# Maxima of head 0 issued once, with repeated 128-row matmuls between their blocks

## The chip, the cores and the metric

## What is computed

A small network on `x` of shape (4, 2048, 256): a layer norm, then an attention with 16 heads of width 16 and a feed-forward part with quantised weights, added to `x`; a second layer norm with a linear attention and a second feed-forward part. The change lies in the first attention:

```
q = xn @ Wq;  latent = (xn @ (Wk + Wv)) @ W_down;  k = latent @ W_up_k;  v = latent @ W_up_v
scores = (q_h @ k_h.T) / 16 * exp(-0.0001 * |i - j|)     # per head, 2048 x 2048
attn = softmax(scores);  out = (attn @ v_h) ... @ Wo
```

A softmax needs the largest score of each query. The kernel computes the scores twice: once queries by keys, only for these maxima, and once keys by queries, for the exponentials and the product with the values.

## The kernel before, in words

The four batches run one after the other, each through eight stages with a meeting of all engines between them. The projection stage (`proj_tensor` and its counterparts on the other engines) makes queries, keys and values and, at its end, the maxima of head 0 and of the first three query blocks of head 1; the heads stage makes everything else of the attention and keeps the maxima of later heads running ahead.

Queries and keys are made in 16 pieces of 128 rows by 512 columns (`queries_or_keys`, fp32). VectorE scales each piece by two decay rows (`decayed`, line 679, two instructions a piece, semaphore `f_ready`), ScalarE and GpSimd split the results into two fp16 parts, and SyncE stores them to DRAM (`qk_rows`, line 721) and loads them back in the layout of the heads (lines 1004 and 1005, semaphore `opnd_loaded`). The first twelve pieces and half of the values (`values_of`, line 619) come first. Then TensorE waits for the operands of head 0. The other four pieces (line 601) and the other half of the values are put between the maxima: a piece of keys after the query blocks 1, 3, 5 and 7, values after 2, 4, 6 and 8. VectorE's L679 for such a piece follows the reductions of the next query block.

The maxima: 16 query blocks of 128 queries (`qb`), for each four chunks of 512 keys (`c`). `maxima_tensor` writes one chunk into a PSUM bank: 48 contraction rows (16 dimensions in three fp16 products), with one matmul left of the diagonal (line 810) and one right of it (line 813), 512 columns in all. Even chunks have their operands on partitions 0 to 47, odd chunks on 64 to 111. In this stage each chunk is issued twice (`times=2`), with the same result. VectorE reduces each bank to one maximum a query (line 828, semaphore `mx_read`). Three banks, 4 to 6, are used in turn: `bank_free` lets a chunk start when the third chunk before it has been read. After 16 blocks VectorE gathers head 0's maxima (line 831), TensorE turns them (`turn_tensor`, line 822) and VectorE scales them (line 836).

Each engine takes its instructions in the order of the code. `again` (line 529) issues matmuls of a constant 128-row weight tile with 512 columns, fp16, into a bank that nobody reads; the norm stage has 30 of them at its start and one after each tile (line 533). Bank 3 (`ps[:, 3]`) holds the pieces 11 and 15 of the projection, bank 0 holds piece 12; the heads stage writes banks 0 to 3 with scores.

Of the kernel before, what the change touches and what calls it, by code (L numbers as in the profile page):

```python
# [9 lines left out]
P = 128  # L10
NT = S // P
KT = D // P
CH = 512
# [50 lines left out]
def bank_of(*use):  # L64
    return 4 + PLACE[use] % RING
# [9 lines left out]
def program(nc, x_d, wq0_d, wk0_d, wv0_d, wo0_d, wdn_d, wuk_d, wuv_d, wg_d, wu_d, wd_d,  # L75
# [7 lines left out]
    with ctx:  # L83
# [3 lines left out]
        def sem(name):  # L87
            return ctx.enter_context(nc.semaphore(name))
# [84 lines left out]
        def settle(eng):  # L173

            eng.sem_inc(settled, 1)
# [352 lines left out]
        def again(bank, times, cols=CH):  # L529

            for _ in range(times):
                nc.tensor.matmul(ps[:, bank, 0:cols], wfc[:, 0, 0:P], wfc[:, 1, 0:cols], start=True, stop=True)
# [41 lines left out]
        f_ready, high_ready, low_vector, low_pool = (sem(n) for n in ("f_ready", "high_ready", "low_vector", "low_pool"))  # L575
# [3 lines left out]
        NP = 2 * len(QK)  # L579
        HALF = len(QK) // 2  # L580
        LATER = HALF + 4
        AFTER = {2 * j + 1: LATER + j for j in range(len(QK) - LATER)}
        LOWS = HALF + 2 * HALF

        def qk_bank(i):
            return ps[:, 4 + i % 4 if i < HALF else i % 4, :]

        def proj_tensor(pe, b):
            def queries_or_keys(i):
                kind, m, c = QK[i]  # L590
                if i >= 4 and not HALF <= i < HALF + 4:
                    pe.wait_ge(f_ready, b * NP + (2 * (i - 4) + 2))
                cols = slice(c * CH, (c + 1) * CH)
                if kind == 0:
                    for k in range(KT):
                        last = nc.tensor.matmul(qk_bank(i), wq0[:, k, m * P:(m + 1) * P],
                                                xnT[:, k, cols], start=(k == 0), stop=(k == KT - 1))
                else:
                    if i < HALF:
                        pe.wait_ge(lat_done, b * NC + (c + 1))  # L600
                    last = nc.tensor.matmul(qk_bank(i), wuk[:, m * P:(m + 1) * P], latT[0:DL, cols],
                                            start=True, stop=True)
                last.then_inc(qk_ready, 1)

            def latent(c):
                for k in range(KT):
                    last = nc.tensor.matmul(ps[0:DL, c, :], wlat[:, k, :], xnT[:, k, c * CH:(c + 1) * CH],
                                            start=(k == 0), stop=(k == KT - 1))
                last.then_inc(lat_ready, 1)

            def values_of(pair):

                if pair:
                    pe.wait_ge(v_done, b * (NT // 2) + pair)
                else:
                    pe.wait_ge(f_ready, b * NP + 2 * HALF)
                for u in range(2):
                    t = 2 * pair + u
                    last = nc.tensor.matmul(ps[:, 7, u * D:(u + 1) * D], latT[0:DL, t * P:(t + 1) * P], wuv[:],
                                            start=True, stop=True)  # L620
                last.then_inc(v_ready, 1)

            for i in range(NC):
                queries_or_keys(i)
            for c in range(NC):
                latent(c)
            for i in range(NC, HALF):
                queries_or_keys(i)
            for i in range(HALF, LATER):
                queries_or_keys(i)  # L630
                values_of(i - HALF)
            pe.wait_ge(opnd_loaded[0], (set_uses(b, 0) + 1) * LOADS_A_HEAD)
            for qb in range(NT):
                for c in range(NC):
                    maxima_tensor(pe, b, 0, qb, c, 2)
                if qb in AFTER:
                    queries_or_keys(AFTER[qb])
                if qb - 1 in AFTER:
                    values_of(AFTER[qb - 1] - HALF)
            pe.wait_ge(opnd_loaded[1], (set_uses(b, 1) + 1) * LOADS_A_HEAD)  # L640
            for qb in range(AHEAD):
                for c in range(NC):
                    maxima_tensor(pe, b, 1, qb, c, 2)
                if qb == 0:
                    turn_tensor(pe, b, 0)

# [66 lines left out]
        def store_parts(sp, b, i):  # L713
# [3 lines left out]
            if i < HALF:  # L717
                sp.wait_ge(low_vector, b * HALF + (i + 1))
                settle(sp)
            sp.wait_ge(low_pool, b * LOWS + (i + 1 if i < HALF else 2 * i - HALF + 2))  # L720
            sp.dma_start(qk_rows[kind, rows, :, :, cols].rearrange("p a s n -> p (a s) n"),
# [54 lines left out]
        QF, QR, KF, KR = range(4)  # L776
# [3 lines left out]
        def rows_of(t, chunk, cols, n=ROWS):  # L780

            base = TILE * (chunk % 2)
            return t[base:base + n, cols]

        def set_uses(b, h):

            j = h % SETS
            return b * (-(-(H - j) // SETS)) + h // SETS

        def bank_free(pe, b, use):  # L790

            if PLACE[use] < RING:
                return
            before = USES[PLACE[use] - RING]
            if before[0] == "diagonal":
                _, h, g, _ = before
                pe.wait_ge(pd_ready, (b * H + h) * (NT // 4) + (g + 1 + 1))
            else:
                pe.wait_ge(mx_read, b * TAKES + TAKEN[before])

        def maxima_tensor(pe, b, h, qb, c, times=1):

            use = ("maxima", h, qb, c)
            s = sets[h % SETS]
            bank_free(pe, b, use)
            edge = min(max(P * (qb + 1) - c * CH, 0), CH)
            bank = ps[:, bank_of(*use), :]
            for _ in range(times):
                if edge:
                    last = nc.tensor.matmul(bank[:, 0:edge], rows_of(s[QF], c, slice(P * qb, P * (qb + 1))),  # L810
                                            rows_of(s[KR], c, slice(c * CH, c * CH + edge)), start=True, stop=True)
                if edge < CH:
                    last = nc.tensor.matmul(bank[:, edge:CH], rows_of(s[QR], c, slice(P * qb, P * (qb + 1))),  # L813
                                            rows_of(s[KF], c, slice(c * CH + edge, (c + 1) * CH)), start=True, stop=True)
            last.then_inc(mx_ready, 1)

        def turn_tensor(pe, b, h):

            use = ("turn", h, 0, 0)
            bank_free(pe, b, use)  # L820
            pe.wait_ge(mxh_ready, b * H + (h + 1))
            nc.tensor.transpose(ps[0:NT, bank_of(*use), 0:P], mxall[:, h, :], ident[:]).then_inc(mx_ready, 1)
# [1012 lines left out]
        @block.tensor  # L1835
        def _(pe):
            pe.sem_inc(xt_ready, 2)
            pe.sem_inc(pv_done, 2)
            pe.sem_inc(tq_ready, 2)
            pe.sem_inc(ht_ready, 2)  # L1840
            pe.sem_inc(y_ready, 2)
            setup_tensor(pe)
            meet(pe, 0)
            settle(pe)
            with pe.Fori(0, B) as b:
                M = b * STAGES + 1
                norm_tensor(pe, b * 2)
                meet(pe, M)
                proj_tensor(pe, b)
                meet(pe, M + 1)  # L1850
                heads_tensor(pe, b)
                verdict_tensor(pe, b)
                meet(pe, M + 2)
                clipped(pe, b, clipped_tensor)
                meet(pe, M + 3)
                ffn0_tensor(pe, b)
                meet(pe, M + 4)
                norm_tensor(pe, b * 2 + 1)
                meet(pe, M + 5)
                ctx_tensor(pe, b)  # L1860
                meet(pe, M + 6)
                ffn1_tensor(pe, b)
                meet(pe, M + 7)
# [122 lines left out]
```

## Time and profile before

| | |
|---|---|
| median of 3 runs | 4781.99 us (4781.81 to 4786.44) |
| the profiled execution's own time | 4785.72 us |
| its span, first to last instruction | 4783.9 us |
| TensorE busy | 4225.4 us (88%) |
| VectorE busy | 3849.2 us (80%) |
| mean granted TensorE clock | 0.945 |

An engine's busy time counts its instructions from start to modelled end; matmuls overlap, so a TensorE that is busy all the time can still run at half clock. The view of stretches gives busy time and number of instructions of each engine in a stretch, and the granted clock there (PEclk). In the view in order of time, a row is a group of like instructions one after the other: start, time from the first's start to the last's end, engine, line, operation, shapes and count; in brackets, how long the engine was idle before and what released it. PE is TensorE's matmuls, PEld its weight loads, DVE VectorE. A matmul's modelled end lies some 0.17 us past the time at which the next may start.

### The profile page before, as it was taken

What the parts mean: (1) busy time and instruction counts of PE and PEld (TensorE: products, weight loads), DVE (VectorE), ACT (ScalarE), POOL (GpSimd) and SP (SyncE); (2) the same over time, 40 slices, a digit from 0 to 9 for tenths busy, and PEclk for the clock granted to TensorE, in tenths of its full rate; (3) what the DMA queues carried; (4) which work ended last, traced back from release to release, by engine and by line L of the source; (5) the groups of instructions that cost most, each with busy time, mean ns of one, the idle gap of its engine ahead of it and who ended that gap; (6) DMA issues with size and microseconds to landing.
All of it is one profiled execution on the core that took longest, in us unless ns stands there. A gap on an engine that the chain in (4) does not pass through costs nothing.

```text
span 4783.9 us, 93382 instructions
## 1 busy us (share of the span) xinstructions
PE 4225.4 (88%) x26214; PEld 1786.4 (37%) x26214; DVE 3849.2 (80%) x6782; ACT 2757.1 (58%) x3778; POOL 1866.2 (39%) x2912
## 2 busy tenths in 40 slices
PE   2899999798899999978889999988898999997988
PEld 1322222365532222245543222225564222222656
DVE  6699999484689999867559999958665999994946
ACT  1388888423438888832344888872243688886224
POOL 0244444451034444443113444445402344444530
PEclk8699999899979999999997999999997899998999
DMA  2412221100132222010033222201003322220000
GB/s 94 111 36 44 48 48 35 43 0 2 66 99 48 48 48 48 22 40 0 11 102 69 48 48 46 45 13 38 0 21 109 61 44 44 48 48 31 15 1 19
DMA packets 107189, 208.16 MB, mean 44 GB/s; under 512 B 21776, under 2 KB 76960, under 8 KB 93904
## 3 DMA queue, kind: packets, MB, share of 16 engines
q1 hardware_dynamic: 106704, 202.26, 17.9%
q8 instruction: 235, 3.85, 0.4%
q14 instruction: 250, 2.05, 0.2%
HBM read 141.90 MB, written 59.24 MB: 42 GB/s over the span
## 4 chain that ended last, share of the span: by engine, by line
DVE 37%; PE 36%; issue 17%; POOL 2%; DVEq 2%; DMA 2%; ACT 2%; SPq 1%; POOLq 0%; ACTq 0%; PEldq 0%
DVE arena L828 22%; PE ps L874 8%; PE ps L813 5%; PE ps L810 5%; PE ps L1647 2%; PE ps L1618 2%; DVE arena L234 2%; DVE arena L225 2%; DVE arena L235 1%; PE ps L1493 1%; PE ps L1511 1%; DVE arena L241 1%; PE ps L1502 1%; DVE arena L242 1%; PE ps L1651 1%
## 5 line engine op out<-in xcount | busy, mean ns | idle before, releaser
L828 DVE TENSOR_REDUCE arena<-ps 128x1 f32<-128x512 f32 x4096 | 2550.5, 683 | 105.2 <-PE ps L813 55.8
L956 ACT ACTIVATE arena<-ps 128x1024 f32<-128x1024 f32 x2048 | 1982.3, 1023 | 384.0 <-PE ps L857 223.1
L874 PE MATMUL ps<-arena 128*32 128x512 f32 x8192 | 1097.9, 608 | 11.4 <-POOL arena L988 11.0
L810 PE MATMUL ps<-arena 48*128 48x512 f16 (+3 forms) x2732 | 917.8, 376 | 81.9 <-DMA arena<-qk_rows 17.3
L813 PE MATMUL ps<-arena 48*128 48x512 f16 (+3 forms) x2496 | 866.4, 381 | 43.2
L986 POOL TENSOR_TENSOR arena<-arena,mask 128x128 f32<-128x128 f32 x1024 | 466.8, 456 | 1101.2 <-ACT arena L956 1089.0
L813 PEld LDWEIGHTS ps<-arena 48*128 48x128 f16 x2496 | 233.9, 98 | 875.0 <-DVE arena L828 812.7
L857 PE MATMUL ps<-arena 49*128 49x512 f16 (+3 forms) x2304 | 539.5, 345 | 16.0 <-ACT arena L956 14.1
L861 PE MATMUL ps<-arena 49*128 49x512 f16 (+3 forms) x2560 | 530.4, 350 | 1.5 <-ACT arena L956 1.5
L988 POOL TENSOR_TENSOR arena<-arena 128x128 f32<-128x128 f32 x1024 | 464.2, 453 | 80.3
L810 PEld LDWEIGHTS ps<-arena 48*128 48x128 f16 x2732 | 242.5, 97 | 665.4 <-DVE arena L828 608.9
L669 POOL TENSOR_TENSOR arena<-arena 128x512 f16<-128x512 f32 x72 | 88.8, 1242 | 797.1 <-ACT arena L650 797.1
L980 POOL TENSOR_TENSOR arena<-arena,mask 128x512 f32<-128x512 f32 x256 | 327.0, 1277 | 139.6 <-ACT arena L948 108.3
L1361 PE MATMUL ps<-wgu,arena 128*128 128x352 f32 x1024 | 330.0, 477 | 8.6 <-DVE arena L1319 6.4
L1418 ACT ACTIVATE arena<-ps 128x704 f32<-128x704 f32 x64 | 48.5, 757 | 458.5 <-PE ps L1361 458.5
L874 PEld LDWEIGHTS ps<-arena 128*32 128x32 f32 x8192 | 161.5, 108 | 246.9 <-issue 154.3
L1361 PEld LDWEIGHTS ps<-wgu,arena 128*128 128x128 f32 x1024 | 194.6, 195 | 129.2 <-issue 29.2
L246 POOL TENSOR_TENSOR arena<-arena 128x704 f32<-128x704 f32 (+1 forms) x128 | 150.3, 1174 | 222.2 <-DVE arena L242 217.1
L861 PEld LDWEIGHTS ps<-arena 49*128 49x128 f16 x2560 | 169.0, 94 | 100.4 <-ACT arena L956 43.3
L857 PEld LDWEIGHTS ps<-arena 49*128 49x128 f16 x2304 | 164.0, 94 | 105.5 <-ACT arena L956 82.2
L1384 PE MATMUL ps<-wdt,arena 128*128 128x256 f32 (+1 forms) x768 | 198.9, 402 | 0.6
L948 ACT ACTIVATE arena<-ps 128x512 f32<-128x512 f32 x256 | 152.8, 597 | 75.3 <-PE ps L845 75.3
(206 smaller groups left out, 4675.6 us busy)
## 6 DMA issues: line engine op xcount, KB each, us to landing
arena<-qk_rows SPq DMA_DIRECT2D x256, 256.0 KB, 5.9
qk_rows<-arena SPq DMA_DIRECT2D x64, 512.0 KB, 3.3
arena<-qk_rows SPq DMA_DIRECT2D x256, 128.0 KB, 6.3
nd_dram<-osb SPq DMA_DIRECT2D x256, 64.0 KB
X<-in_L_attn_x SPq DMA_DIRECT2D x16, 512.0 KB, 4.0
arena<-in_decay SPq DMA_DIRECT2D x4, 2048.0 KB, 7.7
arena<-inv_dram SPq DMA_DIRECT2D x32, 256.0 KB
arena<-nd_dram SPq DMA_DIRECT2D x16, 512.0 KB
```

The lines of the kernel that those rows point to most:

```text
L810: last = nc.tensor.matmul(bank[:, 0:edge], rows_of(s[QF], c, slice(P * qb, P * (qb + 1))), rows_of(s[KR], c, slice(c * CH, c * CH + edge)) ...
L813: last = nc.tensor.matmul(bank[:, edge:CH], rows_of(s[QR], c, slice(P * qb, P * (qb + 1))), rows_of(s[KF], c, slice(c * CH + edge, (c + 1) ...
L828: nc.vector.tensor_reduce(mx4[:, h % 2, qb, c:c + 1], ps[:, bank_of(*use), :], AX, ALU.max).then_inc(mx_read, 1)
L857: last = nc.tensor.matmul(bank[:, 0:edge], rows_of(s[KF], c, keys, ROWS + 1), rows_of(s[QR], c, slice(q0, q0 + edge), ROWS + 1), start=Tru ...
L861: last = nc.tensor.matmul(bank[:, edge:CH], rows_of(s[KR], c, keys, ROWS + 1), rows_of(s[QF], c, slice(q0 + edge, q0 + CH), ROWS + 1), sta ...
L874: last = nc.tensor.matmul(ps[32 * c:32 * c + 32, 7, :], vst[h % SETS][:, kb, :], prob_of(h, kb)[:, c * CH:(c + 1) * CH], start=(kb == 0), ...
L956: nc.scalar.activation(prob_of(h, kb)[:, half * 2 * CH:(half + 1) * 2 * CH], ps[:, 2 * half:2 * half + 2, :].rearrange("p a n -> p (a n)") ...
L980: nc.gpsimd.tensor_tensor(pdiag[(kb // 4) % 2].rearrange("p (a n) -> p a n", a=4), pdiag[(kb // 4) % 2].rearrange("p (a n) -> p a n", a=4) ...
L986: nc.gpsimd.tensor_tensor(blk, blk, mask[:, 0, :], ALU.mult).then_inc(masked, 1)
L988: nc.gpsimd.tensor_tensor(blk, blk, pdiag[(kb // 4) % 2][:, (kb % 4) * P:(kb % 4 + 1) * P], ALU.add).then_inc(prob_fixed, 1)
L1361: last = nc.tensor.matmul(ps[:, 1 + w, 0:HF], xqT[:, u, k, :], wgu[:, k, w * HF:(w + 1) * HF], start=(k == 0), stop=(k == KT - 1))
L1384: last = nc.tensor.matmul(ps[:, 7, 0:D], hqT[0:n, u, m, :], wdt[0:n, m, :], start=False, stop=(m == MT0 - 1))
```

## The change

The second issue of each chunk goes. Two 128-row matmuls of `again` stand ahead of each query block, in the 16 blocks of head 0 and the three of head 1; they write bank 3 up to block 4 and bank 0 from block 5. Sixteen more stand before the wait for head 0's operands, behind a new wait for the decayed pieces that were read from bank 3; a second new wait, at block 5, does the same for bank 0.

```
         LOWS = HALF + 2 * HALF
+        AFTERWARDS = 5
...
+            pe.wait_ge(f_ready, b * NP + 2 * LATER)
+            again(3, 16)
             pe.wait_ge(opnd_loaded[0], (set_uses(b, 0) + 1) * LOADS_A_HEAD)
             for qb in range(NT):
+                if qb == AFTERWARDS:
+                    pe.wait_ge(f_ready, b * NP + 2 * LATER + 2)
+                again(0 if qb >= AFTERWARDS else 3, 2)
                 for c in range(NC):
-                    maxima_tensor(pe, b, 0, qb, c, 2)
+                    maxima_tensor(pe, b, 0, qb, c)
...
             for qb in range(AHEAD):
+                again(0, 2)
                 for c in range(NC):
-                    maxima_tensor(pe, b, 1, qb, c, 2)
+                    maxima_tensor(pe, b, 1, qb, c)
...
-        def maxima_tensor(pe, b, h, qb, c, times=1):
+        def maxima_tensor(pe, b, h, qb, c):
...
-            for _ in range(times):
-                if edge:
-                    last = nc.tensor.matmul(bank[:, 0:edge], ...)
-                if edge < CH:
-                    last = nc.tensor.matmul(bank[:, edge:CH], ...)
+            if edge:
+                last = nc.tensor.matmul(bank[:, 0:edge], ...)
+            if edge < CH:
+                last = nc.tensor.matmul(bank[:, edge:CH], ...)
             last.then_inc(mx_ready, 1)
```

## Rows read from the trace of the kernel before

**Rows 1.** The page's slices: granted TensorE clock in 40 equal slices, in tenths.

```profile
PEclk8699999899979999999997999999997899998999
```

**Rows 2.** Sums by stretch (columns as in the first line), maxima's first part, batches 0, 2.

```profile
core 0: us, PE busy (x) PEld busy (x) DVE busy (x) ACT busy (x) POOL busy (x), PEclk, DMA share, GB/s
172.60:194.50 21.90, 21.88 (x78) 9.49 (x79) 17.34 (x28) 3.42 (x6) 4.53 (x4) 0.50 0.28 99
...
2509.90:2531.80 21.90, 21.84 (x78) 9.44 (x79) 17.35 (x28) 3.42 (x6) 4.53 (x4) 0.50 0.28 98
```

**Rows 3.** The same sums, second part of the maxima (blocks 9 to 15), batch 2.

```profile
2543.80:2560.80 17.00, 17.00 (x68) 5.02 (x66) 17.00 (x28) 1.04 (x2) 2.27 (x2) 0.50 0.83 161
```

**Rows 4.** In order of time: one query block of the first part, batch 2.

```profile
2521.03 2.51 DVE L828 TENSOR_REDUCE arena<-ps 128x1 f32<-128x512 f32 x4
...
2521.77 0.13 PEld L813 LDWEIGHTS ps<-arena 48*128 48x128 f16 x2 [0.84 <-DVE arena L828]
...
2521.86 1.21 PE L601 MATMUL ps<-arena,wuk 64*128 64x512 f32 x1
...
2523.72 1.06 PE L810 MATMUL ps<-arena 48*128 48x512 f16 x2
...
2524.15 0.15 PEld L813 LDWEIGHTS ps<-arena 48*128 48x128 f16 x1 [0.28 <-issue]
2524.58 1.06 PE L813 MATMUL ps<-arena 48*128 48x512 f16 x2
...
2524.82 0.69 DVE L828 TENSOR_REDUCE arena<-ps 128x1 f32<-128x512 f32 x1 [1.28 <-PE ps L810]
```

**Rows 5.** In order of time, VectorE: end of the first part, second part, head 1.

```profile
2542.41 1.28 DVE L679 SCALAR_TENSOR_TENSOR arena<-ps,arena 128x512 f32<-128x512 f32 x2
2543.78 17.04 DVE L828 TENSOR_REDUCE arena<-ps 128x1 f32<-128x512 f32 x28
2560.86 0.22 DVE L831 TENSOR_REDUCE mxall<-arena 128x16 f32<-128x64 f32 x1
...
2564.07 4.93 DVE L828 TENSOR_REDUCE arena<-ps 128x1 f32<-128x512 f32 x8 [0.40 <-PE ps L813]
```

**Rows 6.** Groups by line, TensorE: 2451.2 to 2456.8 at 1.2, 2457.0 to 2460.4 at 2.4.

```profile
L533 PE MATMUL ps<-wfc 128*128 128x512 f16 x14 | 5.9, 614 | 9.3 <-issue 9.3
...
L533 PE MATMUL ps<-wfc 128*128 128x512 f16 x17 | 3.9, 382 | 0.0
```

**Rows 7.** In order of time, TensorE, head steps: at 1.2 GHz, then at 2.4.

```profile
2573.56 0.61 PE L813 MATMUL ps<-arena 48*128 48x512 f16 x2
2574.09 1.93 PE L874 MATMUL ps<-arena 128*32 128x512 f32 x8
...
2577.29 0.39 PE L813 MATMUL ps<-arena 48*128 48x512 f16 x1
2577.61 1.06 PE L874 MATMUL ps<-arena 128*32 128x512 f32 x8
2578.60 0.39 PE L813 MATMUL ps<-arena 48*128 48x512 f16 x1
```

**Rows 8.** Head steps, 2590 to 2640: the stretch's sums, then L874's group.

```profile
2590.00:2640.00 50.00, 47.21 (x367) 13.78 (x367) 49.06 (x81) 41.04 (x47) 24.44 (x46) 1.00 0.20 39
...
L874 PE MATMUL ps<-arena 128*32 128x512 f32 x160 | 21.3, 605 | 0.0
```

**Rows 9.** In order of time: chunks 0 and 3 of block 9, batch 2.

```profile
2543.78 2.51 DVE L828 TENSOR_REDUCE arena<-ps 128x1 f32<-128x512 f32 x4
...
2544.53 0.13 PEld L813 LDWEIGHTS ps<-arena 48*128 48x128 f16 x2 [0.41 <-DVE arena L828]
```

**Rows 10.** In order of time: wait for head 0's operands, batch 2, then batch 3.

```profile
2503.92 1.29 DVE L679 SCALAR_TENSOR_TENSOR arena<-ps,arena 128x512 f32<-128x512 f32 x2 [1.69 <-PE ps L596]
...
2509.96 0.28 PE L810 MATMUL ps<-arena 48*128 48x128 f16 x1 [5.02 <-DMA arena<-qk_rows]
...
3675.52 1.29 DVE L679 SCALAR_TENSOR_TENSOR arena<-ps,arena 128x512 f32<-128x512 f32 x2 [1.68 <-PE ps L596]
...
3678.31 0.23 PE L810 MATMUL ps<-arena 48*128 48x128 f16 x1 [1.77 <-DMA arena<-qk_rows]
```

More of the change, by code:

```diff
@@ L807, in maxima_tensor @@
             bank = ps[:, bank_of(*use), :]
-            for _ in range(times):
-                if edge:
-                    last = nc.tensor.matmul(bank[:, 0:edge], rows_of(s[QF], c, slice(P * qb, P * (qb + 1))),
-                                            rows_of(s[KR], c, slice(c * CH, c * CH + edge)), start=True, stop=True)
-                if edge < CH:
-                    last = nc.tensor.matmul(bank[:, edge:CH], rows_of(s[QR], c, slice(P * qb, P * (qb + 1))),
-                                            rows_of(s[KF], c, slice(c * CH + edge, (c + 1) * CH)), start=True, stop=True)
+            if edge:
+                last = nc.tensor.matmul(bank[:, 0:edge], rows_of(s[QF], c, slice(P * qb, P * (qb + 1))),
+                                        rows_of(s[KR], c, slice(c * CH, c * CH + edge)), start=True, stop=True)
+            if edge < CH:
+                last = nc.tensor.matmul(bank[:, edge:CH], rows_of(s[QR], c, slice(P * qb, P * (qb + 1))),
+                                        rows_of(s[KF], c, slice(c * CH + edge, (c + 1) * CH)), start=True, stop=True)
             last.then_inc(mx_ready, 1)
```

## The prediction

> **What bounds the kernel now.** I read the page's slices first: the row of the granted clock shows the full 2.4 GHz nearly everywhere, with a dip once per batch [rows 1]. The stretch sums then show that the edited stage is this dip. From the first maxima on TensorE stands at 0.50 (1.2 GHz) although it is busy 21.9 of 21.9 us; VectorE works 17.3 of them [rows 2]. In the second part, once the late projections are through, TensorE is still at 0.50 and busy all the time, but VectorE is full as well: 17.00 of 17.00 us [rows 3]. So the stage has two limits, and the duplicate matmuls don't hold the clock: 48-row work without a gap leaves it at 1.2 GHz.
>
> The first part, one query block at a time [rows 4]. VectorE starts the reduction of chunk 0 at 2521.03. Chunk 3 needs the bank that this frees: its weights load at 2521.77 (0.75 later). The projection of the keys queued behind starts at 2521.86, at 0.83; its two instructions (row group 0, fp32) hold that row group until 2523.72, 1.86 in all. Then chunk 0 of the next block is issued twice, 0.86, and 0.24 after its end VectorE can read. 0.83 + 1.86 + 0.86 + 0.24 = 3.79 us, the distance of the two reads of chunk 0 (2524.82 - 2521.03). VectorE needs 2.51 of it and idles 1.28. In every other block two L679 instructions of 0.68 fill that idle time, and a projection of values stands where the keys stood; the distance is the same. Eight such distances lead from block 1 to block 9.
>
> The second part: 28 reductions in 17.04 us, 0.61 each, so 2.43 us a block with no idle time [rows 5].
>
> **The change part by part.** 48-row matmuls on partitions 0 and 64 run side by side; a filler of L533 takes all 128 rows, so it waits for everything ahead of it, and everything behind it waits for it. It stands in the loop just found, between chunk 3 (with the keys or values) and the next block's chunk 0.
>
> *Price of a 512-column pass.* 14 fillers begin in the 5.56 us from 2451.24 to 2456.8: 0.43 us each at 1.2 GHz. 17 begin in 3.4 us once the clock is up: 0.21 [rows 6].
>
> *Price of the change of shape.* The trace has no filler next to a 48-row matmul. The nearest is the value product L874, 128 rows, next to the maxima. L813 at 2577.29 is through after 0.21, yet L874 starts only at 2577.61, 0.11 late; the eight (two rounds of four side by side, two passes each) are through 0.86 later, yet L813 starts after 0.99. At 1.2 GHz: L813 at 2573.56 plus 0.43 is 2573.99, L874 starts at 2574.09 [rows 7]. So 0.10 to 0.13 for each direction. The lower bound is nothing: maxima behind maxima follow without a gap (the L810 pair at 2523.72, L813 at 2524.58) [rows 4]. The upper bound is 0.15, one 48-row weight load at this clock laid open [rows 4]. I take 0.12, since L874 is the only 128-row neighbour. The Trainium skill has another rule ("TensorE: Matmul & The Clock Gate", Part 2, the step on LDWEIGHTS): the next weights load while the current matmul runs, into a background buffer, so the change of shape would cost nothing. By it the sum below would be +19 instead of +33; the rows at L874 speak against it.
>
> *Does the clock rise?* Everything hangs on this. Count rows fed per 512-column pass. Now a block of the second part is 8 x 48 = 384 in 2.43 us, 158 a microsecond, at 1.2 GHz. The head steps at 2.4 GHz [rows 8] do 160 of L874 in 50 us, 20 steps; one step of 2.5 us is 8 x 2 passes x 128 rows on a quarter of the columns, 512, and eight of 48 or 49 rows, 388: 360 a microsecond. After the change a block is 4 x 48 + 2 x 128 = 448: 184 a microsecond at best in the second part. In the first, two blocks with keys and values (fp32 takes two passes: L601 0.86 each, behind 0.15 for its weights; keys and values are each worth 256) make 1408 in 6.2 us at best (2 x 2.43 + 2 x 0.68), 227. Both are nearer to the stretch at half clock. So I take 1.2 GHz for all but the beginning of the stage.
>
> *First part at 1.2 GHz.* Chunk 0 now goes once (0.43 instead of 0.86), but two fillers (0.86) and two changes of shape (0.24) enter the loop: 0.83 + 1.86 + 0.12 + 0.86 + 0.12 + 0.43 + 0.24 = 4.46 against 3.79, +0.67. Eight times: +5.4 a batch. The passes saved on chunks 1 to 3 are worth nothing: they lie beside other work, or wait for a bank.
>
> *Second part at 1.2 GHz.* Here VectorE's cover is used up. From the read of chunk 0: 0.75 to chunk 3, which waits for the bank [rows 9], then 0.43 for it, 0.12, 0.86 for the fillers behind it in the queue, 0.12, chunk 0 at 0.43, and 0.24: 2.95 against 2.43. Only three banks rotate, so TensorE can't run ahead. Seven blocks: 7 x 0.52 = +3.6. The three blocks of head 1 have the same fillers; VectorE's 0.22 for L831, the wait for head 1's operands and the turn hide some of it [rows 5]: about +1.1.
>
> *Sixteen fillers in the wait.* TensorE idles 5.02 us for the operands, and the clock is at 0.50 after it. The last L679 pair there starts at 2503.92 and takes 1.29, so fillers could begin at 2505.2; sixteen of 0.21 end at 2508.7, ahead of the first maxima at 2509.96: no cost in batches 0 to 2. In batch 3 the pair ends at 3676.81 and the maxima begin at 3678.31: the fillers end at 3680.3 and the maxima come 2.0 later [rows 10]. The gain: the first blocks run at 2.4 GHz, where a keys block takes 0.83 + 0.15 + 0.86 + 0.1 + 0.43 + 0.1 + 0.21 + 0.24 = 2.9 and a values block VectorE's 3.8. For one to three blocks that is 0.7 to 2.9 a batch; I take 1.8.
>
> The two new waits on f_ready cost nothing else: the one at block 5 is for an L679 pair that VectorE finishes two blocks earlier, and what stands behind the first one waits for operands anyway.
>
> Sum: 5.4 + 3.6 + 1.1 - 1.8 = +8.3 a batch, four batches +33 us. The profiled execution took 4785.7 (span 4783.9), 3.7 over the median of the three runs, 4782.0. On the median I forecast 4815. Bounds: without a price for the shapes the loops are 4.22 and 2.71, the sum 3.4 + 1.9 + 0.6 - 1.2 = 4.7 a batch, +19, 4801; with 0.15 for each change and only one block saved, 5.9 + 4.1 + 1.3 - 0.7 = 10.6, +42 with 2 for batch 3's wait: 4826.
>
> **Rivals.** (a) The fillers hold the clock through the whole stage. For it: the stage of the repeated fillers ahead (L533) and the head steps run at 1.00 with 128-row work among smaller. Against it: the counts above. Then a keys block takes 2.9 instead of 3.79, four a batch, -3.6; values blocks and the second part (loop 2.05, under VectorE's 2.43) stay with VectorE. Four times -3.6, +2 for batch 3, and up to 2 back at the start of the head steps, which would no longer start at 1.2: 4768. It decides from the first block on. This is also what a rule of the Trainium skill gives ("TensorE: Matmul & The Clock Gate", table "Why this matters for your kernels"): leave no long idle gaps between bursts and the clock stays up. The sixteen fillers close the one gap; but [rows 2, 3] show half clock with no gap at all, so the trace doesn't bear this rule out for work on few rows.
>
> (b) The clock holds in the first part, where 227 is reached, and falls in the second: -3.6 + 3.6 + 1.1, +1 a batch, +2 for batch 3: 4788. Against it: the load swings between blocks, and once at 1.2 GHz the loop is longer and the load smaller, so nothing lifts it again.
>
> (c) The clock falls but the change of shape is free: 4801, slower still.
>
> (d) The change does less than it says, because the fillers slip into times at which TensorE waits for banks: then the second part stays at VectorE's pace, and the four keys blocks gain the 0.43 that chunk 0 loses, -1.7 a batch, +2 for batch 3: 4777. Against it: the fillers stand behind chunk 3 in one queue and need all rows.
>
> **How the numbers follow.** My forecast 0.60; (c) 0.14; (b) 0.09; (d) 0.03; (a) 0.14. A measurement of this kernel tells about 0.2% (9.6 us) from no change. Faster is (a): 0.14. (b) and (d) lie within, mostly: 0.10. The rest is slower: 0.76. The range leaves out (a) and the tails: 4784 to 4828.
>
> **What would show it.** Right: granted clock 0.50 from a few microseconds after the first maxima to the first head steps; reads of chunk 0 4.2 to 4.6 apart in the first part and 2.7 to 3.0 in the second, with VectorE waiting for TensorE in both; gaps of about 0.1 at either end of each pair of fillers; maxima matmuls halved. Wrong: granted clock 1.00 through the stage and blocks of 2.43 in the second part (a); a second part at 2.43 with the clock at 0.50 (d); 2.71 there (c).

## The result and the profile after

The changed kernel takes 4822.1 us (median of four) against 4781.9 before: ratio 1.0079, 95% interval 1.0059 to 1.0099. One of its four runs took 6232.5 us at a mean granted clock of 0.592; it is left out of the ratio. The profiled execution took 4821.9 us, 36.2 longer than that of the kernel before. The forecast was 4815, slower; the time lies in its range.

Below, the sums over the edited stretch, from the first maxima to the last in batch 2, and the same stretch in batch 3 (columns as in [rows 2]).

```profile
core 0: us, PE busy (x) PEld busy (x) DVE busy (x) ACT busy (x) POOL busy (x), PEclk, DMA share, GB/s
...
2529.70:2595.80 66.10, 57.77 (x151) 14.63 (x148) 52.31 (x86) 6.86 (x12) 9.05 (x8) 0.53 0.41 100
3708.60:3773.90 65.30, 56.72 (x151) 14.54 (x148) 52.31 (x86) 6.86 (x12) 9.05 (x8) 0.55 0.40 99
```

From 4 to 6 us after the first read of a bank the clock is at half speed to the end of the stretch, in all four batches, as in [rows 2, 3]. From the first read of a bank to the last, the four batches take 65.2, 65.5, 65.3 and 64.4 us, where they took 57.3 to 57.5. VectorE, busy all through the second part before, now waits in every block.

One block of the first part in order of time, batch 2. In the changed kernel line 834 is the reduction, 816 and 819 are the maxima, 602 keys, 620 values, 686 the decay and 533 the fillers.

```profile
2544.78 2.48 DVE L834 TENSOR_REDUCE arena<-ps 128x1 f32<-128x512 f32 x4 [1.95 <-PE ps L819]
...
2545.53 0.60 PE L819 MATMUL ps<-arena 48*128 48x512 f16 x1 [0.36 <-DVE arena L834]
...
2545.61 2.06 PE L620 MATMUL ps<-wuv,arena 64*128 64x256 f32 x4
...
2547.61 1.03 PE L533 MATMUL ps<-wfc 128*128 128x512 f16 x2
...
2548.58 0.61 PE L816 MATMUL ps<-arena 48*128 48x512 f16 x2
...
2549.22 0.69 DVE L834 TENSOR_REDUCE arena<-ps 128x1 f32<-128x512 f32 x1 [0.76 <-PE ps L819]
```

This is the loop of [rows 4] with the fillers in it. Chunk 3 starts 0.75 after the read of chunk 0, values at 0.83. Fillers follow at 2.83: 1.86 for the values and 0.14 for the change of shape. Chunk 0 starts 0.97 after them (0.86 and 0.11), and VectorE reads 0.64 later: 4.44 us in all, against 3.79.

A block of the second part, batch 2:

```profile
2566.90 2.49 DVE L834 TENSOR_REDUCE arena<-ps 128x1 f32<-128x512 f32 x4 [0.76 <-PE ps L816]
...
2567.65 0.61 PE L819 MATMUL ps<-arena 48*128 48x512 f16 x1 [0.36 <-DVE arena L834]
...
2568.19 1.03 PE L533 MATMUL ps<-wfc 128*128 128x512 f16 x2
...
2569.16 0.92 PE L816 MATMUL ps<-arena 48*128 48x512 f16 x3
...
2569.80 0.69 DVE L834 TENSOR_REDUCE arena<-ps 128x1 f32<-128x512 f32 x1 [0.41 <-PE ps L816]
```

0.75 to chunk 3, 0.54 to the fillers (0.43 and 0.11), 0.97 to chunk 0, 0.64 to the read: 2.90. Before, four reductions followed without a gap [rows 5].

The wait in batch 3, where the sixteen were expected to come late:

```profile
3702.96 1.29 DVE L686 SCALAR_TENSOR_TENSOR arena<-ps,arena 128x512 f32<-128x512 f32 x2 [1.68 <-PE ps L597]
...
3704.31 4.06 PE L533 MATMUL ps<-wfc 128*128 128x512 f16 x18 [0.33 <-DVE arena L686]
...
3708.73 0.69 DVE L834 TENSOR_REDUCE arena<-ps 128x1 f32<-128x512 f32 x1 [4.48 <-PE ps L819]
```

TensorE goes from the sixteen straight on to the two fillers of block 0, so the operands had landed by then. VectorE waits 4.48 us; in the kernel before it waited 2.14:

```profile
3678.95 0.69 DVE L828 TENSOR_REDUCE arena<-ps 128x1 f32<-128x512 f32 x1 [2.14 <-PE ps L813]
```

In batch 0 the same wait fell from 6.30 to 4.48 us. The four together grew from 20.1 to 20.4.

### The profile page after: what moved, and what is told of

Its sections match the earlier page's. It is cut to its first block, busy times and chain, and to the rows that moved or that the text cites. A ratio compares the mean times of both kernels' runs of the same rounds, so it can differ in the third digit from the quotient of the medians.

```text
span 4820.1 us, 93090 instructions
## 1 busy us (share of the span) xinstructions
PE 4244.0 (88%) x26066; PEld 1766.7 (37%) x26066; DVE 3852.8 (80%) x6782; ACT 2758.0 (57%) x3778; POOL 1866.6 (39%) x2912
## 4 chain that ended last, share of the span: by engine, by line
PE 39%; DVE 37%; issue 15%; POOL 2%; DVEq 2%; ACT 2%; DMA 1%; SPq 1%; POOLq 0%; ACTq 0%; PEldq 0%
DVE arena L834 22%; PE ps L880 9%; PE ps L819 5%; PE ps L816 4%; PE ps L1653 2%; PE ps L533 2%; PE ps L1624 2%; DVE arena L234 2%; DVE arena L225 2%; DVE arena L235 1%; PE ps L1499 1%; PE ps L1517 1%; PE ps L867 1%; DVE arena L241 1%; PE ps L1508 1%
## 5 line engine op out<-in xcount | busy, mean ns | idle before, releaser
L816 PE MATMUL ps<-arena 48*128 48x512 f16 (+3 forms) x2560 | 849.5, 363 | 70.2 <-DVE arena L834 5.7
L819 PE MATMUL ps<-arena 48*128 48x512 f16 (+3 forms) x2304 | 797.9, 363 | 65.7 <-DVE arena L834 22.9
L819 PEld LDWEIGHTS ps<-arena 48*128 48x128 f16 x2304 | 214.5, 95 | 875.6 <-DVE arena L834 832.6
L816 PEld LDWEIGHTS ps<-arena 48*128 48x128 f16 x2560 | 221.2, 94 | 657.9 <-DVE arena L834 610.9
L533 PE MATMUL ps<-wfc 128*128 128x512 f16 x584 | 204.4, 461 | 35.0 <-issue 16.6
```

## The experiments

The theory: two 128-row fillers at 1.2 GHz lengthen the loop from chunk 3 to the next block's chunk 0, since they wait for both halves of the array and hold both. The rivals: the sixteen and their wait cost the time; the second issue was needed; any added pass costs it; the clock doesn't matter; the change of shape is free. Ratios are to the kernel before, run beside; the times of blocks come from one profile each.

**No fillers between the blocks.**

```
-                again(0 if qb >= AFTERWARDS else 3, 2)
...
-                again(0, 2)
```

> The changed kernel without the two fillers ahead of each query block; the sixteen in the wait stay. Theory (the two 128-row fillers lengthen the loop from chunk 3 to the next block's chunk 0): the whole loss goes. Second part back at VectorE's 2.43 us a block with the clock still at 0.50; keys blocks 0.83 + 1.86 + 0.43 + 0.24 = 3.36 instead of 3.79, values blocks 3.8 (VectorE); -1.7 a batch for four keys blocks, some more where the sixteen leave the first block at 2.4 GHz, +2 in batch 3: 4768 to 4778, below the kernel before. Rival A (the loss comes from the sixteen fillers or the new wait behind them): it stays at 4822. Rival B (the duplicates were needed, each kept something up): second part slower than 2.43, 4800 or more.

Measured: 4765.6 us, ratio 0.9964 (0.9949 to 0.9978). VectorE in order of time, first part (line 832 is the reduction, 684 the decay):

```profile
2505.60 2.48 DVE L832 TENSOR_REDUCE arena<-ps 128x1 f32<-128x512 f32 x4 [0.88 <-PE ps L817]
2508.00 0.68 DVE L684 SCALAR_TENSOR_TENSOR arena<-ps,arena 128x512 f32<-128x512 f32 x1
2508.60 0.68 DVE L684 SCALAR_TENSOR_TENSOR fmore<-ps,arena 128x512 f32<-128x512 f32 x1
2509.20 2.47 DVE L832 TENSOR_REDUCE arena<-ps 128x1 f32<-128x512 f32 x4
2512.55 2.48 DVE L832 TENSOR_REDUCE arena<-ps 128x1 f32<-128x512 f32 x4 [0.88 <-PE ps L814]
```

Behind keys the distance is 3.35 (2512.55 - 2509.20; 3.36 expected), the other 3.60; blocks of the second part take 2.39 at half clock. The loss is gone and with it rivals A and B. It fell a little below the expected range because VectorE's own pace is 3.60 and 2.39, not 3.8 and 2.43: before, VectorE did not quite set the pace where I had read that it did.

**One filler instead of two.**

```
-                again(0 if qb >= AFTERWARDS else 3, 2)
+                again(0 if qb >= AFTERWARDS else 3, 1)
...
-                again(0, 2)
+                again(0, 1)
```

> One 128-row filler ahead of each block instead of two. Theory: the clock stays at 0.50; the measured loops of the changed kernel (4.44 and 2.89) lose one pass of 0.43: 4.01 in the first part and 2.47 in the second, both just above the kernel before (3.79, 2.43). 8 x 0.22 + 7 x 0.04 + about 0.3 for head 1, less 0.9 for the first block: +1.4 a batch, 4788. Rival C (the change of shape costs nothing, the two passes cost more than 0.43 each): nearer to the middle between 4770 and 4822, 4796.

Measured: 4788.8, ratio 1.0020 (1.0010 to 1.0030). VectorE in order of time, first part:

```profile
2528.80 2.48 DVE L834 TENSOR_REDUCE arena<-ps 128x1 f32<-128x512 f32 x4 [0.33 <-PE ps L819]
2532.81 2.48 DVE L834 TENSOR_REDUCE arena<-ps 128x1 f32<-128x512 f32 x4 [1.53 <-PE ps L819]
```

The blocks are 4.01 and, in the second part, 2.47 apart, both as expected. So a filler costs one pass, and the remainder over the loop without any (4.01 - 0.43 - 3.35 = 0.23) is the two changes of shape. C is out.

**Five fillers.**

```
-                again(0 if qb >= AFTERWARDS else 3, 2)
+                again(0 if qb >= AFTERWARDS else 3, 5)
...
-                again(0, 2)
+                again(0, 5)
```

> Five 128-row fillers ahead of each block instead of two. Theory (what costs is the clock at 1.2 GHz while fillers stand in the loop): a block then feeds 4 x 48 + 5 x 128 = 832 rows a pass, over 300 a microsecond, near the head steps (360) that run at 2.4 GHz, so the granted clock should be 1.00 through the stage; a pass is 0.21 and the loops 0.83 + 1.0 + 0.1 + 1.07 + 0.1 + 0.21 + 0.24 = 3.6 (keys; values stay with VectorE at 3.8) and 0.75 + 0.21 + 0.1 + 1.07 + 0.1 + 0.21 + 0.24 = 2.7. 4 x -0.2 + 7 x 0.27 + 0.6: +1.7 a batch less what a warm start gives the head steps, +2 in batch 3: 4775 to 4793. More fillers, yet faster than two. Rival D (each filler costs its time, the clock stays at 0.50 whatever they do): 4.44 + 1.28 = 5.7 and 2.89 + 1.28 = 4.2, +24 a batch: 4910 or more.

Measured: 4785.7, ratio 1.0006 (0.9996 to 1.0016). The stretch in two batches, first to last maxima:

```profile
core 0: us, PE busy (x) PEld busy (x) DVE busy (x) ACT busy (x) POOL busy (x), PEclk, DMA share, GB/s
173.80:231.10 57.30, 45.80 (x205) 16.04 (x202) 51.26 (x86) 6.86 (x12) 9.08 (x8) 1.00 0.46 107
...
2514.70:2572.00 57.30, 45.77 (x203) 16.05 (x202) 51.28 (x86) 6.86 (x12) 9.07 (x8) 1.00 0.49 110
```

The clock is 1.00 from end to end in all four batches; keys blocks take 3.48, values blocks 3.60, the second part 2.68. More than twice the fillers, and 36 us less than with two: what makes two so dear is that they, and all else in the loop, run at half clock. D is out. Two fillers at full clock were not run.

**Two fillers of 48 rows on the odd half.**

```
-                again(0 if qb >= AFTERWARDS else 3, 2)
+                few(0 if qb >= AFTERWARDS else 3, 2)    # wfc[64:112] by wfc[64:112], 512 columns
...
-                again(0, 2)
+                few(0, 2)
```

> Two fillers of the same 512 columns ahead of each block, but with 48 contraction rows on partitions 64 to 111, the shape of an odd chunk. Theory (a 128-row filler waits for both halves of the array and holds both): these go on the odd half while keys, values and chunk 0 use the other; chunk 0 isn't behind them any more. Loops as without fillers, 3.36 and 2.43, clock 0.50: 4768 to 4778. Rival E (any two more passes in TensorE's queue cost their 0.86 a block at this clock): 3.36 + 0.86 = 4.22 and 2.71, 4801.

Measured: 4769.1, ratio 0.9974 (0.9964 to 0.9983). In order of time, a keys block (here 607 is keys, 537 the fillers):

```profile
2516.93 0.60 PE L824 MATMUL ps<-arena 48*128 48x512 f16 x1 [0.58 <-DVE arena L839]
...
2517.01 1.21 PE L607 MATMUL ps<-arena,wuk 64*128 64x512 f32 x1
...
2517.32 1.06 PE L537 MATMUL ps<-wfc 48*128 48x512 f16 x2
```

The fillers begin while the keys run. Blocks are 3.35, 3.60 and 2.39 apart, as with no filler, but for block 1, which in three batches still ran at 2.4 GHz (2.39 to 2.43). E is out: the same two passes cost nothing on the half that isn't in the loop.

**The same on the even half.** The edit is the one above with `wfc[0:48]`.

> Two 48-row fillers ahead of each block as in the run on the odd half, but on partitions 0 to 47, where keys, values and chunk 0 go. Theory: they lie in the loop, but with no change of shape and no wait for chunk 3. First part: the 3.35 measured without fillers plus two passes of 0.43 = 4.20 (4.44 with 128 rows, so the two changes of shape are the 0.24 between); second part 0.75 + 0.86 + 0.43 + 0.24 = 2.28, under VectorE's 2.39, so 2.39 (2.89 with 128 rows). 8 x 0.41 - 7 x 0.03, little for head 1: +3 a batch, 4793. Rival F (the 0.24 is something else, such as a longer drain of 512 columns, that every filler has): 4.44 here too, 4800; rival G (the half doesn't matter): 4769, as on the odd half.

Measured: 4797.4, ratio 1.0026 (1.0017 to 1.0036). VectorE in the first part (839 is the reduction):

```profile
2526.16 2.48 DVE L839 TENSOR_REDUCE arena<-ps 128x1 f32<-128x512 f32 x4 [0.54 <-PE ps L821]
2530.38 2.48 DVE L839 TENSOR_REDUCE arena<-ps 128x1 f32<-128x512 f32 x4 [1.73 <-PE ps L821]
```

4.21 on the whole (4.22 between these two) and, in the second part, 2.39: as expected. The time is 4 over the expected 4793 and nearer to F's 4800; the blocks decide, and they put F and G out. This splits the changed kernel's loops. Of 4.44, two passes in the loop are 0.86 and the changes of shape 0.23. In the second part 2.90 instead of 2.39 comes from the fillers' 128 rows: with the same two passes they also wait for chunk 3 and change the array's shape twice, and so the loop outgrows VectorE's pace.

**No fillers at all.** The sixteen and both new waits go too.

```
-            pe.wait_ge(f_ready, b * NP + 2 * LATER)
-            again(3, 16)
...
-                if qb == AFTERWARDS:
-                    pe.wait_ge(f_ready, b * NP + 2 * LATER + 2)
-                again(0 if qb >= AFTERWARDS else 3, 2)
...
-                again(0, 2)
```

> Maxima once, no fillers at all, neither between the blocks nor the sixteen in the wait. Theory: as the run without fillers between the blocks (3.35, 3.60, 2.39 at 0.50), only the first blocks are at 1.2 GHz from the start and no batch's maxima wait for fillers: within 4 us of that run, 4762 to 4772. Rival H (the sixteen carry the gain): back to 4778 or more.

Measured: 4770.4, ratio 0.9971 (0.9959 to 0.9984), blocks 3.35, 3.60 and 2.39. H is out: taking the second issue away is the gain, and the fillers spend it.

**Maxima twice, with the sixteen.**

```
+            pe.wait_ge(f_ready, b * NP + 2 * LATER)
+            again(3, 16)
             pe.wait_ge(opnd_loaded[0], ...)
```

> The kernel before, maxima twice, with the sixteen fillers in the wait added. Theory: the sixteen buy at most one block at 2.4 GHz (3.79 to 3.0 or so) and cost up to 2 where the operands are there early; then the blocks are 3.79 and 2.43 at 0.50 as before: 4779 to 4786, no change. Rival A (the sixteen and the new wait cost the 40): above 4800.

Measured: 4779.9, ratio 0.9996 (0.9986 to 1.0006), no change. In the profiled execution the stretch takes 55.6 to 56.3 us instead of 57.3 to 57.5, since block 1 runs at 2.4 GHz for the most part (2.42 to 2.83); of these 5.8 us in all the medians show 2.9, which isn't clear of the noise. A is out a second time.

**64-row fillers on the odd half, to hold the clock without lengthening the loop.**

```
-                again(0 if qb >= AFTERWARDS else 3, 2)
                 for c in range(NC):
                     maxima_tensor(pe, b, 0, qb, c)
+                    few(0 if qb >= AFTERWARDS else 3, 4 * (c % 2))    # wfc[64:128]
...
-                again(0, 2)
                 for c in range(NC):
                     maxima_tensor(pe, b, 1, qb, c)
+                    few(0, 4 * (c % 2))
```

> Maxima once; instead of the two 128-row fillers, four fillers of 64 rows on partitions 64 to 127 after chunk 1 and four after chunk 3 of each block; the sixteen stay. Theory: they stay off the half with keys, values and chunk 0, need no change of shape, and at 2.4 GHz four take 0.86, inside the wait between odd chunks. A block feeds 4 x 48 + 8 x 64 = 704 rows a pass in 2.39 us, 295 a microsecond, near the 310 of the five 128-row fillers that ran at 1.00, so the clock should hold: keys blocks 0.83 + 1.0 + 0.21 + 0.24 = 2.3, under VectorE's 2.39, values blocks 3.60, second part 2.39. Against the run without fillers between the blocks that is 4 x -0.96 a batch: 4752, 0.6% under the kernel before. Rival I (the clock looks at whole-array matmuls only, or the fillers hold up odd chunks): at 0.50 four passes take 1.7, chunk 1 comes late and blocks take 3 to 4: 4800 or more.

Measured: 4803.1, ratio 1.0037 (1.0016 to 1.0057): a miss. Batch 0 cut where its clock fell, then batch 1 whole:

```profile
core 0: us, PE busy (x) PEld busy (x) DVE busy (x) ACT busy (x) POOL busy (x), PEclk, DMA share, GB/s
172.00:198.00 26.00, 22.30 (x143) 10.98 (x140) 26.00 (x44) 5.50 (x10) 6.81 (x6) 1.00 0.33 116
198.00:238.00 40.00, 39.14 (x119) 13.53 (x120) 25.75 (x43) 1.36 (x3) 2.27 (x2) 0.52 0.47 93
1350.50:1400.60 50.10, 45.33 (x265) 20.11 (x262) 50.07 (x85) 6.86 (x12) 9.09 (x8) 1.00 0.56 134
```

In batches 1 and 3 the clock held to the end, and the blocks were the expected 2.39, 3.59 and 2.39, 50.1 us in all, with VectorE busy 50.07 of 50.10. In batches 0 and 2 it fell where the keys and values between the blocks end; from there a block took 4.27, the price of ten passes of 0.43 on one half at half clock: eight fillers and the two odd chunks. So the loop arithmetic was right at 2.4 GHz; rival I's 3 to 4 at 1.2 had left the odd chunks out. The same work held the clock in two batches and lost it in two, so my reading of the load that suffices was not safe; what tipped it isn't known.

**The same with two more on the even half from block 9 on.**

```
+                if qb == 9:
+                    pe.wait_ge(f_ready, b * NP + 2 * 13 + 2)
+                few(1, 2 * (qb > 8), slice(0, TILE))    # wfc[0:64]
                 for c in range(NC):
...
+                few(1, 2, slice(0, TILE))               # ahead of head 1's blocks
```

> The run with 64-row fillers on the odd half, and from block 9 on, where the clock fell in two of four batches, two more of 64 rows on partitions 0 to 63 ahead of each block (head 1's too). Theory: a second-part block then feeds 832 rows a pass in 2.39 us, 348 a microsecond; at 2.4 GHz its loop is 0.75 + 0.43 + 0.21 + 0.24 = 1.63, under VectorE's 2.39, so they cost nothing and the clock holds through the stage in all batches: every batch like the two that held it (2.39 and 3.59 in the first part, 2.39 in the second, 50.1 from the first read to the last against 57.4 before). 4 x -7.3, part of it given back where the maxima wait for the sixteen (up to 2 in a batch): 4753 to 4760, 0.5% under the kernel before and under the run without fillers between the blocks (4766). Rival I (two batches held the clock by the phase they met and more work doesn't decide it): the clock falls again in some batch, blocks of 4.2 or more, 4775 to 4830 from run to run.

Measured: 4762.4, ratio 0.9959 (0.9946 to 0.9972), the lowest median of the study, 2.4 over the expected range. Two of the four batches, each from first to last maxima:

```profile
core 0: us, PE busy (x) PEld busy (x) DVE busy (x) ACT busy (x) POOL busy (x), PEclk, DMA share, GB/s
172.30:223.00 50.70, 45.98 (x287) 20.33 (x282) 50.24 (x86) 6.86 (x12) 9.09 (x8) 1.00 0.56 133
...
3662.10:3712.60 50.50, 45.74 (x287) 20.41 (x282) 50.09 (x85) 6.85 (x12) 9.09 (x8) 1.00 0.54 132
```

In the profiled execution the clock held in all four batches, and VectorE is the only limit left: 50.5 to 50.9 us a batch instead of 57.3 to 57.5, 6.7 less. Of these 27 us the profiled execution shows 23.8. Against the run with no fillers between the blocks (54.1 to 54.3 a batch) the stage gains 14 us, the two profiled executions differ by only 6.6, and the ratios' intervals overlap: that this kernel is faster than that one isn't shown. One of its twelve runs took 4790.4. No trace shows its stages, but its mean granted clock over the whole execution was 0.964, against 0.967 to 0.975 in the other eleven, and 0.963 in the profiled execution of the run before, whose clock fell in two batches. It probably fell here too, so rival I isn't out.

## Why the prediction was right

**The clock.** It stayed at 0.50, as argued from the rows fed: the decisive step, and five fillers show the other side of it. Rival (a) is what they bring about, at a price in the loop that makes it no gain. That rows fed are the right measure isn't shown: the 64-row run fed the same in all four batches and kept the clock in two.

**The first part.** 4.44 us measured for 4.46 worked out. The gain from the sixteen was over-sized: one block partly at 2.4 GHz, where I had allowed one to three (3.60, 3.95, 3.76 and 2.84 for block 1 in the four batches), so 0.9 instead of 1.8. The part's net is +4.2 a batch (mean of four, block 1 to block 9: 34.5 against 30.3) where I had +3.6.

**The second part.** 2.89 for 2.95, against 2.42 for 2.43: +0.47 a block where I had 0.52. With block 15 and head 1, +3.6 a batch instead of +4.7: I had over-sized head 1, where the wait for its operands and the turn hid more.

**The change of shape.** 0.11 to 0.14 in the trace after, 0.23 for the pair in two experiments; I had taken 0.12 each. Rival (c) is out. The price rested on L874, a product of another shape and type, and held for fp16 fillers.

**The sum.** The stage grew by 31.0 us in the four batches (33 forecast). Batch 3's wait adds 2.3, which I had worked out as 2.0 but left out of the sum; the waits of batches 0 and 1 give 2.0 back, so that the four come to 0.3. The other 4.9 of the 36.2 lie outside the stretch, for example in the feed-forward part of batch 1, where the shift between the two traces grows from 17.1 to 18.6; their cause wasn't tested. The medians are 40.2 apart, some 7 more than the forecast; that it is no further off is in part luck, as the errors in the two parts (0.6 too little and 1.1 too much a batch) partly cancel.

**What I misread.** I took values blocks and the second part for VectorE's limit. They were within 0.2 and 0.04 us of it, but not at it: without the second issue VectorE's reductions follow each other at 0.60 instead of 0.61 us, and a values block takes 3.60, not 3.79. In the second part of the kernel before, VectorE was busy all the time and yet followed TensorE. Here are chunk 3 of block 9 (its second issue) and its reduction in the kernel before, then the same without fillers between the blocks:

```profile
2544.93 0.63 PE L813 MATMUL ps<-arena 48*128 48x512 f16 x1
...
2545.60 0.69 DVE L828 TENSOR_REDUCE arena<-ps 128x1 f32<-128x512 f32 x1
...
2530.70 0.60 PE L817 MATMUL ps<-arena 48*128 48x512 f16 x1 [0.58 <-DVE arena L832]
...
2531.76 0.68 DVE L832 TENSOR_REDUCE arena<-ps 128x1 f32<-128x512 f32 x1
```

Before, the reduction starts 0.04 us after the matmul's modelled end (2545.60 - 2545.56), and nearly all others of the part 0.04 to 0.05 after theirs; where VectorE visibly waits it is 0.03. Without the second issue it is 0.46. So TensorE set the pace of 2.42 by the loop of the three banks: 0.75 until a bank is free, 0.86 for both issues, 0.21 to the read, 1.82 for three reductions. With both issues at 2.4 GHz (block 0 of the run with maxima twice) a block takes 2.40. The misreading made little difference to this forecast. Rivals (a) and (d) are priced some 4 us too high by it, and a forecast for dropping the second issue alone would be too.

## What to carry to other kernels

A filler that should cost nothing must lie outside the loop that sets the pace: follow the chain from the freed buffer to the next read, and put it on the part of the array (here the odd half) that the chain doesn't use. Inside that loop, work that is meant to raise the clock and falls short of that is worse than none, because it is paid at half speed: two fillers cost 57 us against none between the blocks, five only 20. Doubling useful matmuls to keep an engine busy is a cost to measure on its own; here dropping them alone gave 0.3%.

## What the runs showed of the hardware

Being busy did not set the clock. With two 48-row fillers on the even half TensorE was busy 55.9 of 60.5 us and the granted clock 0.51; with five 128-row fillers it was busy 45.8 of 57.3 us and the clock 1.00. The Trainium skill ("TensorE: Matmul & The Clock Gate", table "Why this matters for your kernels") asks for a stream of matmuls without long idle gaps; in these traces that was neither enough (48 rows without a gap ran at 1.2 GHz, busy 21.9 of 21.9 us [rows 2]) nor was the busier stretch the one at 2.4 GHz.

Between a pass on 128 rows and one on 48 about 0.11 us stay open in each direction, at both clocks: 0.11 and 0.11 around two fillers at 1.2 GHz, 0.10 and 0.12 around five at 2.4. Passes on 48 and 64 rows on the same half follow each other without it: ten in 4.27 us in the 64-row run.

TensorE did not start its matmuls strictly in the order of the code, though the description of the kernel says so. In the kernel before, block 3 of batch 2:

```profile
2519.18 0.61 PE L813 MATMUL ps<-arena 48*128 48x512 f16 x1
...
2519.93 1.06 PE L810 MATMUL ps<-arena 48*128 48x512 f16 x2
```

The first is chunk 1, on the odd half, the second chunk 0, which comes first in the code and waits for the even half behind the values. In the changed kernel's blocks above no maxima of a block start ahead of its 128-row fillers, which use both halves.

VectorE's reductions take 0.68 us each by the profile but follow each other every 0.60 us when their banks are ready.
